# Softmax sums of the second attention in four column groups, and the products of a step grouped by shape

### What is the reference?

```python
def _L1_attn_ref(X, Wq, Wk, Wv, Wpost):
    ...
    Q = (X @ Wq).reshape(n, s, NUM_HEADS, KEY_WIDTH)
    K = (X @ Wk).reshape(n, s, NUM_HEADS, KEY_WIDTH)
    V = (X @ Wv).reshape(n, s, NUM_HEADS, VALUE_WIDTH)
    inv_sqrt_d = 1.0 / math.sqrt(KEY_WIDTH)
    raw_attn = jnp.einsum('bshe,bthe->bsth', Q, K * inv_sqrt_d)
    attn = jax.nn.softmax(raw_attn, axis=2)
    A = jnp.einsum('bsth,bthe->bshe', attn, V).reshape(n, s, NUM_HEADS * VALUE_WIDTH)
    A = jax.nn.gelu(A, approximate=False)
    P = A @ Wpost
    return X + P

# --- layer 1 (sandwich) ---
x = x + _layernorm(_L1_attn_ref(_layernorm(x, axis=-1), L1_attn_Wq, L1_attn_Wk, L1_attn_Wv, L1_attn_Wpost), axis=-1)
x = x + _layernorm(_L1_ffn_ref(_layernorm(x, axis=-1), L1_ffn_w_gate, L1_ffn_w_up, L1_ffn_w_down), axis=-1)
```

### What was edited?

The sums of a key tile are made by four products of 32 stationary columns, each over 256 columns of `c_pt`, where there were two of 64 over 512. Rows 0 to 31 and 32 to 63 of `p_n` then hold the first and second 256 queries of the first head, rows 64 to 127 those of the second. Within a step the order becomes: scores of two tiles, values of two tiles, sums of two tiles. At the end of a job VectorE copies 256 columns out, takes reciprocals in two pieces, and eight copies of 32 rows by 256 columns (four for each head) lay the result out again as 64 rows by 512 for each head.

```diff
+        self.rows = B.sb("c_rows", 256, F32)
...
-            for hd in range(2):
-                ins = nc.tensor.matmul(p_l[hd * 64:(hd + 1) * 64, :], B.ones[:, 0:64],
-                                       p[:, hd * 512:(hd + 1) * 512], tile_position=(0, hd * 64), **fl)
+            pt_free[k] = fl, p
+
+        def add_up(J, tc, k, te):
+            fl, p = pt_free[k]
+            for qd in range(4):
+                ins = nc.tensor.matmul(p_l[qd * 32:(qd + 1) * 32, 0:256], B.ones[:, 0:32],
+                                       p[:, qd * 256:(qd + 1) * 256], tile_position=(0, qd * 32), **fl)
             pt_free[k] = PE.inc(ins)
             if tc == NT - 1:
                 finish(J, pt_free[k])
...
-            t_s = DVE.inc(v.tensor_copy(self.sums[:], p_l))
+            t_s = DVE.inc(v.tensor_copy(self.rows[:], p_l[:, 0:256]))
             t_cp = st["ev"] = DVE.inc(v.tensor_copy(self.pvs[:], p_o))
             self.load_job(J + NK)
 
             def piece(q4):
                 DVE.wait(t_s)
-                DVE.inc(v.reciprocal(self.sums[:, q4 * 128:(q4 + 1) * 128], self.sums[:, q4 * 128:(q4 + 1) * 128]))
+                part = self.rows[:, q4 * 128:(q4 + 1) * 128]
+                DVE.inc(v.reciprocal(part, part))
+
+            def place(hd):
+
+                DVE.wait(DVE.tok())
+                for half in range(2):
+                    src = self.rows[hd * 64 + half * 32: hd * 64 + half * 32 + 32, :]
+                    for r in range(2):
+                        DVE.inc(v.tensor_copy(self.sums[hd * 64 + r * 32: hd * 64 + r * 32 + 32,
+                                                        half * 256:(half + 1) * 256], src))
...
-            for q4 in range(4):
-                B.after(2.5 + 2.0 * q4, lambda q4=q4: piece(q4))
+            for k2 in range(2):
+                B.after(2.5 + 2.0 * k2, lambda k2=k2: piece(k2))
+                B.after(6.5 + 2.0 * k2, lambda k2=k2: place(k2))
             B.after(10.5, last)
 
         for J in range(64):
             for k in range(NT // 2):
                 cur = [scores(J, 2 * k), scores(J, 2 * k + 1)]
-                for a in prev:
-                    weigh(*a)
+                for part in (weigh, add_up):
+                    for a in prev:
+                        part(*a)
                 prev = cur
```

### Where does the old version spend its time?

The page is one execution under the profiler, slowest core; times in us unless marked ns, Lnnn a source line. Parts: engine busy times, 40 slices in busy tenths (PEclk is TensorE's granted clock), DMA queues, the critical chain, the costliest instruction groups (busy, mean ns, idle before and its releaser), DMA issues.

```text
span 3459.2 us, 50302 instructions; the slowest of 8 cores (3443.0 to 3459.2 us)
## 1 busy us (share of the span) xinstructions
PE 3125.4 (90%) x17362; PEld 1285.0 (37%) x17670; DVE 1515.7 (44%) x2452; ACT 1853.8 (54%) x1948; POOL 648.8 (19%) x1136
## 2 busy tenths in 40 slices
PE   4999984999999987689999999999899899999898
PEld 2444432444444432233333333333333333333333
DVE  2556754665566432243344344344344344344332
ACT  1444432333333338866676676676766666676421
POOL 1345441322222220020120120120120120120211
PEclk9999997999999999989999999999999999999999
DMA  7336576444443236433244243243234234243232
GB/s 165 116 122 177 151 144 135 109 127 109 112 121 105 86 102 132 112 115 127 89 139 133 86 140 128 92 136 129 96 128 128 97 128 130 90 138 116 73 119 92
DMA packets 192761, 412.80 MB, mean 119 GB/s; under 512 B 49920, under 2 KB 74496, under 8 KB 191360
## 3 DMA queue, kind: packets, MB, share of 16 engines
q1 hardware_dynamic: 180144, 369.70, 32.7%
q0 software_dynamic: 12368, 39.85, 7.5%
HBM read 357.06 MB, written 104.86 MB: 134 GB/s over the span
## 4 chain that ended last, share of the span: by engine, by line
PE 74%; ACT 7%; DVE 6%; DMA 6%; issue 5%; POOL 2%; DVEq 0%; ACTq 0%; POOLq 0%; SPq 0%
PE ps L1274 10%; PE ps L1322 10%; PE ps L1286 10%; PE ps L717 9%; PE ps L710 6%; PE ps L1087 6%; PE p_t L1106 6%; ACT c_pt L95 5%; PE p_n L1109 4%; PE ps L474 3%; PE ps L518 3%; PE p_n L417 3%; DMA a_wkT<-l_wkT 1%; DMA c_v<-s_v 1%; PE ps L1206 1%
## 5 line engine op out<-in xcount | busy, mean ns | idle before, releaser
L95 ACT ACTIVATE c_pt<-ps,negm 128x1024 bf16<-128x1024 f32 x1024 | 1075.1, 1110 | 238.6 <-PE ps L1089 237.4
L1106 PE MATMUL p_t<-c_pt,c_v 128*64 128x512 bf16 x2048 | 411.8, 398 | 5.6 <-DVE c_pvs L1120 5.1
L1087 PE MATMUL ps<-c_q,c_k 64*128 64x512 bf16 x1024 | 333.2, 388 | 86.1 <-ACT c_pt L95 72.6
L1109 PE MATMUL p_n<-c_pt,ones 128*64 128x512 bf16 x2048 | 399.8, 386 | 0.0
L1322 PE MATMUL ps<-c_wd,c_hh 128*128 128x512 bf16 x1485 | 346.8, 383 | 27.3 <-DVE c_o L1212 20.6
L1274 PE MATMUL ps<-c_h,c_wg 128*128 128x512 bf16 x1476 | 358.2, 381 | 7.4 <-ACT c_pt L95 3.0
L1286 PE MATMUL ps<-c_h,c_wu 128*128 128x512 bf16 x1476 | 356.6, 380 | 5.8 <-DVE c_th L1280 3.0
L1089 PE MATMUL ps<-c_q,c_k 64*128 64x512 bf16 x1024 | 335.2, 390 | 0.0
L1280 DVE SCALAR_TENSOR_TENSOR c_th<-c_th,ps 128x512 f32<-128x512 f32 x192 | 131.9, 687 | 458.7 <-ACT c_th L95 458.7
L151 POOL TENSOR_SCALAR c_pof<-c_pof 128x1 f32<-128x1 f32 x32 | 6.6, 206 | 1440.4 <-DVE c_pof L144 1440.4
L95 ACT ACTIVATE c_th<-ps 128x512 f32<-128x512 f32 x192 | 114.6, 597 | 279.5 <-PE ps L1274 276.8
(11 more groups left out here) (191 smaller groups left out, 4323.4 us busy)
## 6 DMA issues: line engine op xcount, KB each, us to landing
c_wg<-s_wg SPq DMA_DIRECT2D x192, 256.0 KB, 2.7
c_wu<-s_wu SPq DMA_DIRECT2D x192, 256.0 KB, 3.0
s_x<-r_xt SPq DMA_DIRECT2D x64, 512.0 KB, 3.6
c_k<-s_k SPq DMA_DIRECT2D x64, 512.0 KB, 4.4
c_v<-s_v SPq DMA_DIRECT2D x64, 512.0 KB, 5.3
r_xa<-x SPq DMA_DIRECT2D x32, 512.0 KB, 5.3
r_xt<-x SPq DMA_DIRECT2D x32, 512.0 KB, 4.2
r_xa<-s_x SPq DMA_DIRECT2D x32, 512.0 KB, 4.6
```

Of the source, the lines that this page charges most:

```text
L95: return self.ACT.inc(self.nc.scalar.activation(*a, **k))
L1087: nc.tensor.matmul(bank[:, 0:512], k_[0:64, tc * 128:(tc + 1) * 128], q_[0:64, :], start=True, stop=True, tile_position=(0, 0))
L1106: nc.tensor.matmul(p_o[hd * 64:(hd + 1) * 64, :], v_[:, tc * 128 + hd * 64: tc * 128 + (hd + 1) * 64], p[:, hd * 512:(hd + 1) * 512], tile ...
L1109: ins = nc.tensor.matmul(p_l[hd * 64:(hd + 1) * 64, :], B.ones[:, 0:64], p[:, hd * 512:(hd + 1) * 512], tile_position=(0, hd * 64), **fl)
```

### What were the times without the change?

| | before |
|---|---|
| time, median of 3 runs | 3463.09 us (3458.26 to 3525.87) |
| time of the profiled execution | 3460.22 us |
| its span, slowest core (core 2) | 3459.2 us |
| TensorE (PE) busy | 3125.4 us, 90% |
| ScalarE (ACT) busy | 1853.8 us, 54% |
| VectorE (DVE) busy | 1515.7 us, 44% |
| mean granted TensorE clock, core 2 | 0.967 of full |
| products of the values, L1106 | x2048, 411.8 us busy |
| products of the sums, L1109 | x2048, 399.8 us busy |
| products of the scores, L1087 and L1089 | x1024 each, 333.2 and 335.2 us busy |
| exponentials, L95 into `c_pt` | x1024, 1075.1 us busy, 1110 ns each |
| reciprocals, L1125 | x256, 227.7 us busy, 922 ns each |

### What was predicted before the run?

TensorE was taken to bound the kernel outside the first attention group; 0.18 us saved on sums less 0.11 for a change of shape, net 0.07 to 0.09 us times 448 steps, 31 to 40 us, gave 3428 us, range 3405 to 3470.

### What happened to the run time?

Faster: a run takes 0.56% less time than it did.

| | before | after |
|---|---|---|
| time, median | 3460.82 us (4 runs, 3458.26 to 3525.87) | 3441.51 us (4 runs, 3440.42 to 3443.65) |
| ratio to before | 1 | 0.9944, 95% interval 0.9916 to 0.9971 |
| span of the profiled execution, mean of the 8 cores | 3453.2 us | 3430.3 us |
| VectorE (DVE) busy, page | 1515.7 us | 1565.1 us |
| idle of TensorE until an exponential was done (L1087, after: L1088), page | 72.6 us | 93.3 us |

The kernel became faster by 19.3 us, 0.56%, a bit over half of the 35 us that were forecast. Taken once more beside each other, the two had medians of 3461.0 and 3440.8 us, 20.2 us apart. In all times of the experiments, executions in which the cores of one half of the chip showed a lower clock and took longer are left out; where only two were left, both are given.

The account below looks back on a forecast made before the run.

Parts of the forecast that it names:

- the four sum products run at once: In a step's sums: four groups over 256 columns take 0.12 us a key tile instead of 0.21, saving 0.18 us a step.
- one more change of shape, at about 0.1 us: Between 64-column values and 32-column sums: one new change costs 0.11 us a step, kept to one for two tiles by grouping.
- the sum on TensorE: Over 448 steps: net saving of 0.07 to 0.09 us a step, 31 to 40 us in all.
- nothing in the first eight jobs: First attention group: ScalarE busy 131.08 of 150 us against 113.47 for TensorE, so its 64 steps give nothing.
- VectorE does two reciprocals less and eight short copies more for each job, off the path: VectorE's work for each job: the exchange of reciprocals for copies was taken to lie off the path, with no cost given.
- The rival that was named: Sums on TensorE: only two column groups run at once, sums stay 0.43 us a step, 49 us added, 3512 us; no separate chance.

### Why was the prediction right or wrong?

The forecast was 3428 us in a range of 3405 to 3470, and "within 2%". The measured 3441.5 us (ratio 0.9944, 95% interval 0.9916 to 0.9971, 19.3 us less than before) lies in the range and on the forecast side, with a bit over half of the forecast gain. The range also held the time before, so the hit by itself says little: TensorE's part was forecast almost exactly, and a cost that had been put at nothing took half of it back.

**Right: the four sum products run at once.** It was argued that a key tile's sums, four products of 32 columns over 256 instead of two of 64 over 512, would go from 0.21 us to about 0.12. In the timeline the eight of two tiles and the change of shape behind them take 0.34 us; less 0.11 for the change that is 0.23, or 0.12 a tile.

**Right: one more change of shape, at about 0.1 us.** The price was read from the distance between the last sums and the next 128-column product. With the four column groups kept and the old order put back, which adds two changes of shape to a step, the kernel took 3528.5 us, and the 448 steps concerned took 83.9 us more: 0.094 us for each change. The Trainium skill, "TensorEngine Tiling (Array Packing)", section Key Properties, says that changing the tiling mode drains TensorE, and gives no price. The traces agree in so far as each change added 0.09 to 0.13 us; what TensorE does in that time they don't show. With the new order alone, values and sums both still 64 columns wide, the kernel took 3459.4 us, no change: grouping only pays for what the new shape would cost.

**Right: the sum on TensorE.** Forecast were 31 to 40 us from 448 steps at 0.07 to 0.09 us, with nothing in the first eight jobs (a job has 8 steps, and the other 448 steps are those of jobs 9 to 64). With the placing of the reciprocals left out, the 448 steps were 42.4 us shorter than before, 0.095 us each (39.9 us by the mean of all eight cores). In the first eight jobs ScalarE went on setting the pace: it was busy for 133.05 of 150 us after, 131.08 before. They still gave a little, about 3 us where nothing was forecast: from the end of job 1 to that of job 8 it was 129.3 us before and 126.1 after (means of eight cores, 125.3 when taken once more).

**Wrong: "VectorE does two reciprocals less and eight short copies more for each job, off the path".** This is the step that failed, and the main cause of the smaller gain: the eight copies that bring the reciprocals back into the layout of the values gave back 21.8 of 42.4 us. The 448 steps took 1782.4 us before, 1761.8 after, and 1740.0 with the copies left out (means of four cores; without the copies, twelve of a core's last products of a job were held up beside GpSimd additions instead, by 12.2 us in all, but the profile shows nobody who waited for them). Counted by their own length they look harmless: eight of 0.283 us are 2.3 us a job, and two reciprocals of 0.92 us and half a copy from PSUM (0.69 to 0.425 us) go, 2.1 us. Two things were overlooked.

- *They wait for GpSimd.* Of 512 copies on core 4 the median is 0.283 us and the longest 2.467; all together take 170.8 us instead of 512 x 0.283 = 144.9. The long ones run beside a GpSimd addition of 2.35 us. Some of them stand in VectorE's order in front of the layer norm statistics of the projection; behind those wait ScalarE's normalisation, the exponentials, and TensorE's next scores. With eight reductions over an axis of length one in their place, cut so that each takes 0.285 us (which leaves 120 columns of each half undivided), none waited and the 448 steps took 1748.0 us instead of 1761.8: 13.8 us came back, with number, place and own length of the instructions unchanged. Some of what the copies cost TensorE is not waiting but a lower granted clock: it was at 1.2 GHz for 74 us of these steps, and for 64 us with the copies left out; TensorE was busy in 55 and 47 us of that, and half of the difference, about 4 us, is the estimate of what it cost.
- *VectorE's slack in front of the statistics is small.* With no placing the steps took 1740.0 us, with four reductions of 0.41 us a job 1742.2, with eight of them 1755.6. Up to about 1.6 us a job there seems to be room, which is about what the two dropped reciprocals had left (1.84 us); beyond it each further microsecond a job cost 8 us over 56 jobs (15.6 - 2.2 = 13.4 us for 1.64 us more). Where exactly the room ends was not measured.

The rival that was named, that only two column groups run at once (3512 us), did not come true. The path that did act led through an engine that was 44% busy; the forecast gave no reason for putting its part at nothing. The cost did not depend on how busy VectorE is on average, but on what stands behind a wait in its fixed order: the trace of the kernel before showed a GpSimd addition of 2.35 us beside the very place of the new copies.

What stays open: what sets the granted clock here, and how the remaining 8 us of own length divide over the places where they stand in front of something urgent. Running the same copies at another moment was not tried.

### What carries over to other kernels?

When products on TensorE are split into narrower column groups, count the changes of shape as well as the columns: here each cost 0.094 us, about as much as the four narrow products of a key tile, so the split only paid after the products of two tiles were grouped. When a new layout on TensorE needs a repair on VectorE, cost the repair by its place in that engine's order and by what GpSimd does at that moment, not by its length and the engine's busy share; here an f32 copy within SBUF was the wrong instruction beside large GpSimd additions, and even a slower one that does not wait was better (3435.3 us for 3440.8).

### What did the runs show of the hardware that was not expected?

- An f32 copy of VectorE from SBUF to SBUF (32x256, 0.283 us) stood still for up to 2.2 us while a GpSimd addition of 128x1024 f32 (2.35 us) ran; a one-source reduction over the same data (0.410 us; 60 of the 512 on each core ran beside such an addition, and none took over 0.419), reciprocals (four in 3.38 us from 2028.69 us on core 5 of the kernel before, with such an addition from 2029.74) and an addition with one source in PSUM did not. The Trainium skill, "SBUF — State Buffer", section "SBUF: two separate sides", has the rule: VectorE and GpSimd share a pair of ports that is locked for a whole instruction, and an f32 SBUF copy is of the kind that needs it. The traces agree (2.467 us at most against 0.283 us).
- The same page and section of the Trainium skill counts instructions with two SBUF inputs among those that need the shared ports while GpSimd reads SBUF. The product at the end of a job has two. In the kernel before it never was over 694 ns, but on no core did one run beside such an addition; after the change one on each core did, here on core 4:

```profile
L1146 DVE TENSOR_TENSOR c_a<-c_pvs,c_sums x64: 691/693/2500, 1327.4 to 3224.7; 128x512 bf16<-128x512 f32 x64
```

  With the placing left out, the product comes earlier and meets more additions. The view by tile, core 4, and one place in its timeline:

```profile
L1146 DVE TENSOR_TENSOR c_a<-c_pvs x64: 691/693/2439, 1324.3 to 3198.1; 128x512 bf16<-128x512 f32 x64
```

```profile
2011.90 2.35 POOL L1359 TENSOR_TENSOR c_z<-c_z,c_o 128x1024 f32<-128x1024 f32 x1 [3.25 <-ACT c_o L95]
2012.36 2.44 DVE L1146 TENSOR_TENSOR c_a<-c_pvs 128x512 bf16<-128x512 f32 x1
```

  On that core twelve of the 64 products ran beside such an addition; these twelve were held up, by 12.2 us in all, and no other was. This agrees with the rule.
- The copy is quick for its width: 256 columns in 0.283 us, where the reduction needs 0.410 us for 256 and 0.285 us for 136, that is 1.04 ns a column. Whether the quick form is quick and waits for one and the same reason was not tested.
